# A Mamba-2 mixer on one core: the causal mask moved into the product of the differences, and the low halves of the weights moved from GpSimd to VectorE

## What was changed

The identity-times-mask product goes. The tables DS and DM take the mask into spare rows of their contraction: DM's new rows hold the mask's large negative value, DS's rows hold a step. The step differs for the two halves of a chunk's columns, so DS is kept twice, and each matrix of differences is made by two products of 256 columns instead of a mask product and a product of 512 columns each. One more small DMA a turn refreshes the second DS. The low halves of the weights are made by VectorE, for A behind `weights(A, 0)` and for B at the end of the turn. On ScalarE `keep_turned(A)` comes ahead of `silu_x(B)`.

```diff
 def load_differences(b, tile):
     for h in range(2):
         sp.dma_start(DM[8:10, :, h, :]..., csm[b, :, ds(tile, 2), h, :]).then_inc(sem("dm_loaded"), 16)
-    sp.dma_start(DS[0:8, :, :, :]..., csn[b, :, ds(tile, 2), :, :]...).then_inc(sem("dm_loaded"), 16)
+    for s in range(2):
+        sp.dma_start(DS[0:8, s, :, :, :]..., csn[b, :, ds(tile, 2), :, :]...).then_inc(sem("dm_loaded"), 16)
...
 def differences(u, h):
     if u == A and h == 0:
-        pe.wait_ge(sem("dm_loaded"), t.value(48, 48))
+        pe.wait_ge(sem("dm_loaded"), t.value(64, 64))
     pe.wait_ge(sem("m_ex"), t.head(u, h - 1))
-    pe.matmul(ps[:, BD_, :], identb[:, :], negm[:, :], start=True, stop=False)
-    pe.matmul(ps[:, BD_, :], DS[:, u, h, :], DM[:, u, h, :], start=False,
-              stop=True).then_inc(sem("m_d"), 1)
+    sides = lambda v: v.rearrange("p (c s i) -> p s c i", c=CHUNKS, s=2)
+    for s in range(2):
+        mm = pe.matmul(sides(ps[:, BD_, :])[:, s, :, :], DS[:, s, u, h, :],
+                       sides(DM[:, u, h, :])[:, s, :, :], start=True, stop=True)
+    mm.then_inc(sem("m_d"), 1)
...
         silu_x(A)
         silu_z(A)
+        keep_turned(A)
         silu_x(B)
-        keep_turned(A)
...
 # GpSimd
-    if more:
-        keep_low(t, A + 2)
     if back is not None:
         add_squares(a_)
         add_squares(b_)
-    if more:
-        keep_low(t, B + 2)
...
 # VectorE
+def keep_low(t, u):
+    dve.wait_ge(sem("m_wh"), t.at(u))
+    dve.tensor_tensor(WL[:, u % 2, :, :], WZX[:, u % 2, :, :], WH[:, u % 2, :, :].bitcast(fp32),
+                      ALU.subtract).then_inc(sem("m_wl"), 1)
...
     if fr:
         weights(A, 0)
+    if more:
+        keep_low(t, A + 2)
+    if fr:
         tap(1, B)
...
         weights(B, 0)
+    if more:
+        keep_low(t, B + 2)
```

More of the change, by code:

```diff
@@ L135, in macaron @@
         DM = sb("DM", [P, 2, 2, SEQ], f32r)
-        negm = sb("negm", [P, HALF], bf16)
         ps = ctx.enter_context(nc.psum_tensor("ps", [P, 8, HALF], fp32))
@@ L219, in macaron @@
         WH, WL = [v[:, :, 0:DK * 2 * P].rearrange("p a (k c) -> p a k c", k=DK) for v in (HH, HL)]
-        DS = ring[:, 0, 0:4 * P].rearrange("p (u h j) -> p u h j", u=2, h=2)
+        DS = ring[:, :, :].rearrange("p a c -> p (a c)")[:, 0:8 * P].rearrange("p (s u h j) -> p s u h j", s=2, u=2, h=2)
         CSH, CSL = HH[0:SH, 0, :], HL[0:SH, 0, :]
@@ L269, in macaron @@
         IND = mp.take(SEQ)
+        STEP = mp.take(2, P)
         assert mp.at <= loads_at, (mp.at, loads_at)
@@ L1042, in macaron @@
             "scalar": ["m_cv", "m_xs", "m_sz", "m_e", "m_wos", "m_wh", "m_xk", "m_sq"],
-            "vector": ["m_c1", "m_c2", "m_conv", "m_t1", "m_t2", "m_t3", "m_yg", "m_xw"],
-            "pool": ["m_ya", "m_wl"],
+            "vector": ["m_c1", "m_c2", "m_conv", "m_t1", "m_t2", "m_t3", "m_yg", "m_xw", "m_wl"],
+            "pool": ["m_ya"],
             "sync": [],
@@ L1114, in load_differences @@
                     sp.dma_start(DM[8:10, :, h, :].bitcast(fp32), csm[b, :, ds(tile, 2), h, :]).then_inc(sem("dm_loaded"), 16)
-                sp.dma_start(DS[0:8, :, :, :].rearrange("p u h j -> p (u h j)").bitcast(fp32),
-                             csn[b, :, ds(tile, 2), :, :].rearrange("r t h j -> r (t h j)")).then_inc(sem("dm_loaded"), 16)
+                for s in range(2):
+                    sp.dma_start(DS[0:8, s, :, :, :].rearrange("p u h j -> p (u h j)").bitcast(fp32),
+                                 csn[b, :, ds(tile, 2), :, :].rearrange("r t h j -> r (t h j)")
+                                 ).then_inc(sem("dm_loaded"), 16)
             for par in range(2):
@@ L1454, in close @@
                 mm.then_inc(sem("mix_ss"), 1)
+            pe.wait_ge(sem("m_xl"), 1)
             turns(pe, step, close)
@@ L1562, in mix_pool @@
         def mix_pool(pool):
-            pool.memset(DS.bitcast(fp32), 0.0)
+            pool.memset(STEP, 1.0)
             pool.memset(IND, 0.0)
@@ L1567, in mix_pool @@
             pool.wait_ge(sem("dm_step"), 1)
-            pool.memset(DS[0:10, :, :, :].bitcast(fp32), 1.0)
+            pool.affine_select(out=STEP, in_=STEP, compare_op=ALU.is_ge, fill=0.0, base=9,
+                               pattern=[[-SP, 2], [1, P]], channel_multiplier=-1)
+            halves = IND.rearrange("p (c i) -> p c i", i=SP)
+            pool.affine_select(out=halves, in_=halves, compare_op=ALU.not_equal, fill=MASKED, base=-10,
+                               pattern=[[0, 2 * CHUNKS], [-1, SP]], channel_multiplier=1)
+            pool.drain().then_inc(sem("dm_step"), 1)
+            pool.wait_ge(sem("dm_step"), 2)
+            pool.memset(STEP[0:10, :, :], 1.0)
             quarters = IND.rearrange("p (c i) -> p c i", i=P)
@@ L1573, in mix_pool @@
                 pool.drain().then_inc(sem("dm_step"), 1)
-                pool.wait_ge(sem("dm_step"), s + 2)
+                pool.wait_ge(sem("dm_step"), s + 3)
             pool.tensor_copy(DM.rearrange("p u h e -> p (u h) e"), IND.unsqueeze(1).broadcast_to([P, 4, SEQ]))
+            for s in range(2):
+                pool.tensor_copy(DS[:, s, :, :, :].rearrange("p u h j -> p (u h) j"),
+                                 STEP[:, s, :].unsqueeze(1).broadcast_to([P, 4, P]))
             pool.drain().then_inc(sem("dm_made"), 1)
@@ L1582, in mix_pool @@
             pool.wait_ge(sem("m_xl"), 1)
[L1584 to L1591, removed]
             pool.wait_ge(sem("prep_done"), 2)
@@ L1613, in step @@
                     add_squares(b_)
-                if more:
-                    keep_low(t, B + 2)
             turns(pool, step, close)
         def mix_vector(dve):
+            def keep_low(t, u):
+                dve.wait_ge(sem("m_wh"), t.at(u))
+                dve.tensor_tensor(WL[:, u % 2, :, :], WZX[:, u % 2, :, :], WH[:, u % 2, :, :].bitcast(fp32),
+                                  ALU.subtract).then_inc(sem("m_wl"), 1)
+            for par in range(2):
+                keep_low(Turn(dve, 0), par)
             dve.wait_ge(sem("prep_done"), 2)
@@ L1788, in _ @@
             pool.tensor_copy(identb[:, :], ident[:, :])
-            pool.affine_select(out=negm[:, :].rearrange("p (c i) -> p c i", i=P),
-                               in_=zerob[:, :].rearrange("p (c i) -> p c i", i=P), compare_op=ALU.is_ge, fill=MASKED,
-                               base=0, pattern=[[0, CHUNKS], [1, P]], channel_multiplier=-1)
             pool.drain().then_inc(sem("const_ready"), 1)
```

## What the kernel has to compute

```python
zxbcdt = hidden_states @ W_in
z, xbc, dt = ...
xbc = _causal_conv1d(xbc, conv_w, conv_b)          # 4 taps, then silu
dA_cs = jnp.cumsum(dt * A, axis=2)                 # within a chunk
diff = dA_cs[:, :, :, None] - dA_cs[:, :, None, :]
L = jnp.exp(jnp.where(tril, diff, -jnp.inf))
Y = jnp.einsum('bcign,bcjgn,bcijgh,bcjghp->bcighp', Cm, Bm, L, dtx)
# + states carried from earlier chunks, + D * x
yg = y * _silu(z)
yn = yg * rsqrt(mean(yg * yg) + EPS) * norm_w
return yn @ W_out
```

## The kernel as it stood

| | |
|---|---|
| median of 3 runs | 1005.59 us |
| profiled execution | 1005.52 us, span 1003.8 us |
| TensorE (PE) busy | 866.1 us, 86% |
| VectorE (DVE) busy | 801.5 us, 80% |
| ScalarE (ACT) busy | 617.4 us, 62% |
| GpSimd (POOL) busy | 306.8 us, 31% |
| low halves on GpSimd, line 1587 | 64 times, 84.3 us, 1317 ns each |
| squares added on GpSimd, line 1605 | 64 times, 83.3 us, 1301 ns each |

### One profiled run, no edit

How to read it: one execution, slowest core, us unless ns; L and a number is a source line. 1 busy time by engine, 2 the same in 40 slices (tenths; PEclk the granted TensorE clock), 3 DMA queues, 4 the chain that set the end, 5 groups by cost and what they waited for, 6 DMA issues and landing times. The chain is left out here.

```text
span 1003.8 us, 18239 instructions
## 1 busy us (share of the span) xinstructions
PE 866.1 (86%) x5344; PEld 698.6 (70%) x5344; DVE 801.5 (80%) x1296; ACT 617.4 (62%) x1058; POOL 306.8 (31%) x288
## 2 busy tenths in 40 slices
PE   4846699775986379999999999999999999999695
PEld 3744598564874157777777777877777777777484
DVE  4997922898545738999999999999999999998654
ACT  2523731443643557787778778777877877786373
POOL 2331000343664022333322233332233333222464
PEclk9978756995995689999999999999999999999798
DMA  5003540100001212222222222212222221220001
GB/s 204 1 0 74 90 58 1 63 0 1 1 0 42 54 62 72 82 75 81 69 79 82 70 82 75 84 67 76 85 69 83 74 82 68 79 72 33 1 0 42
DMA packets 71620, 58.53 MB, mean 58 GB/s; under 512 B 37344, under 2 KB 53472, under 8 KB 71456
## 3 DMA queue, kind: packets, MB, share of 16 engines
q1 hardware_dynamic: 71584, 58.08, 19.6%
HBM read 53.61 MB, written 4.46 MB: 58 GB/s over the span
## 5 line engine op out<-in xcount | busy, mean ns | idle before, releaser
L1641 DVE SCALAR_TENSOR_TENSOR arena<-ps,arena 128x511 f32<-128x511 f32 (+2 forms) x192 | 143.2, 746 | 27.6 <-ACT arena L1479 12.0
L1587 POOL TENSOR_TENSOR HL<-arena,HH 128x512 fp32r<-128x512 f32 x64 | 84.3, 1317 | 223.4 <-ACT HH L1471 181.8
L1605 POOL TENSOR_TENSOR arena<-arena 128x512 f32<-128x512 f32 x64 | 83.3, 1301 | 216.0 <-ACT arena L1520 216.0
L1660 DVE TENSOR_TENSOR arena<-arena 128x384 f32<-128x384 f32 (+2 forms) x192 | 127.3, 719 | 16.1 <-ACT arena L1515 16.1
L1404 PE MATMUL ps<-arena 128*128 128x256 f32 x512 | 127.4, 391 | 0.2 <-DVE arena L1691 0.2
L1649 DVE TENSOR_TENSOR arena<-arena 128x512 f32<-128x512 f32 x128 | 118.1, 923 | 0.0
L1485 ACT ACTIVATE arena<-ps 128x512 f32<-128x512 f32 x128 | 76.0, 594 | 66.5 <-PE ps L1369 65.0
L1349 PE MATMUL ps<-XH,HH 128*128 128x512 f32 x256 | 112.4, 439 | 3.6 <-POOL HL L1587 3.6
L425 PE MATMUL ps<-XH,ring 128*128 128x512 f32 x224 | 91.0, 406 | 17.5 <-DVE arena L519 14.2
L1404 PEld LDWEIGHTS ps<-arena 128*128 128x128 f32 x512 | 91.6, 188 | 19.7 <-issue 5.3
L1349 PE MATMUL ps<-XL,HH 128*128 128x512 f32 x256 | 100.7, 393 | 0.0
(11 more groups left out here) (218 smaller groups left out, 1893.8 us busy)
## 6 DMA issues: line engine op xcount, KB each, us to landing
arena<-in_w_zx SPq DMA_DIRECT2D x64, 256.0 KB, 3.2
arena<-cs_rows SPq DMA_DIRECT2D x64, 256.0 KB
arena<-in_w_out SPq DMA_DIRECT2D x64, 128.0 KB, 9.3
W<-in_w SPq DMA_DIRECT2D x1, 2304.0 KB, 10.3
arena<-in_w_gu SPq DMA_DIRECT2D x1, 1536.0 KB, 15.5
feature_rows<-arena SPq DMA_DIRECT2D x8, 192.0 KB, 2.6
arena<-feature_rows SPq DMA_DIRECT2D x24, 64.0 KB, 3.0
X<-in_x SPq DMA_DIRECT2D x1, 1024.0 KB, 5.7
```

Of the source, the lines that this page charges most:

```text
L1587: pool.tensor_tensor(WL[:, u % 2, :, :], WZX[:, u % 2, :, :], WH[:, u % 2, :, :].bitcast(fp32), ALU.subtract).then_inc(sem("m_wl"), 1)
L1605: pool.tensor_tensor(YA[:, back, :], YA[:, back, :], YQ[:, u % 2, :], ALU.add).then_inc(sem("m_ya"), 1)
L1641: dve.scalar_tensor_tensor(CV[:, u, s:SEQ], ps[:, BX, 0:SEQ - s], CVP[:, ds(t.tile(front, u), 1), TAPS - 1 - s:TAPS - s].squeeze(1), CV[:, ...
L1660: ins = dve.tensor_tensor(XW[:, u, lo:lo + n, :].rearrange("p c (h e) -> p c h e", h=2), blocks(XTK[:, u, 0:n * P]), D6[:, front, lo:lo + ...
```

## A guess before measuring

The prediction took TensorE, fed closely by VectorE, to bound the mixer's turns. About -0.25 us a turn over 32 turns gave -8 us, the mixer's start under 1 us: 1005.6 - 8 = 998 us, range 987 to 1008 us.

## Timing with the edit

The edit saved 1.3% of the run time.

The kernel after takes 993.42 us (992.76 to 994.40, four runs) against 1005.91 us before in the same session: a ratio of 0.9873, 95% interval 0.9853 to 0.9892. That is 12.5 us less.

A forecast was written before the change was run, and what follows sets the result against it.

The forecast's parts named there:

- TensorE sets the pace, VectorE's relief is mostly off the path.: In the mixer's turns TensorE hardly waits and bounds the time; relieving VectorE of GpSimd collisions gains some 0.2 us a turn.
- VectorE comes out about 0.4 us a turn lighter.: On VectorE each turn: two added subtractions cost 1.4 us, two GpSimd collisions costing 1.8 us go, leaving about 16.0 us.
- A pair of differences costs 0.40 to 0.50 us, so TensorE gains nothing to 0.1 us a turn.: On TensorE: four pairs a turn, each 0.40 to 0.50 us against 0.46 us before, taken as nothing to -0.1 us.
- A fourth DMA behind VectorE's low half lands later.: Rival: differences' tables land later, 0.3 us more wait in each of 32 turns, about 1012 us; slower given 0.20.
- The time, 998 us.: Whole kernel: 998 us, down from 1005.6 us, with 0.66 for faster by over 0.2%.

## Looking back

### Why the prediction was right on the time, and where two of its steps missed

The main cause: before the change two cycles were nearly equally long, one through VectorE and one through TensorE, and the change shortens both. With the low halves alone moved to VectorE the kernel took 1001.27 us, with the mask alone moved into the differences' product 999.00 us, against 1004.87 us before in that session (ratios 0.9946 and 0.9940); together they give 0.9873, 993.42 us. A turn of the loop took 17.48 us before. With the mask alone it took 17.35 us, held by VectorE; with the low halves alone 17.0 to 17.2 us where TensorE was busy all the time, and more where the tables of the differences landed late.

- **"TensorE sets the pace, VectorE's relief is mostly off the path."** The step rested on one turn of 17.13 us in which TensorE was shown busy all the time. That turn is written out between the two loops; those of the loop take 17.48 us, TensorE is shown busy for 17.20 us of them, and between 420 and 880 us it waits 5.9 us for ScalarE's copies of turned tiles. With the mask alone, which makes TensorE's list about 0.7 us a turn shorter, a turn of the loop got only 0.13 us shorter, and TensorE waited 9.2 us for VectorE's gate; so TensorE did not set the pace alone. The relief forecast, 0.2 us a turn or some 6 us, was nevertheless near in size: the low halves alone brought about 0.5% (5.4 us by the ratio, 3.6 us by the medians). With them alone TensorE was busy for 17.15 of 17.16 us in a turn in which the tables of the differences came in time; in other turns it waited for them, 6.3 us in all.

- **"VectorE comes out about 0.4 us a turn lighter."** Right: 0.52 us, with two subtractions of 0.68 us added and collisions with GpSimd taken away. The masked product that ran beside the low half took 1.58 us and now takes 0.68 us; the weighing of the tiles beside squares and the other low half took 3.13 us and now takes 2.24 us. This weighing still collides with GpSimd's squares: its three operations took 2.24 us beside them, and the same three for the turn's other unit 1.09 us without. The taps, with one operand from PSUM, were not slowed: three of them took 2.54 us beside 1.28 us of GpSimd, and 2.53 us without. This is the rule of the Trainium skill, page "SBUF — State Buffer", section "Who interferes with whom": a VectorE instruction with two SBUF inputs contends with a GpSimd instruction that reads SBUF, and issue order decides which one is blocked; with at most one SBUF input, outside the modes that use two ports, it does not contend. The trace agrees in all three places.

- **"A pair of differences costs 0.40 to 0.50 us, so TensorE gains nothing to 0.1 us a turn."** This term was mis-sized. In a running stream the pair takes 0.23 us, half of the 0.46 us of mask and difference; the first two pairs of a turn take 0.34 and 0.40 us, and the four together save about 0.7 us. The yardstick was wrong: the output products are plain float32, and the profile shows 512 matmuls on their line where the program has 256 (64 units of four), so each runs as two matmuls with a load of weights each. Eight of these with 256 columns took 1.99 us, the last one shown as 0.39 us, so they follow each other every 0.23 us. The differences are of the fp32r type, like the projections, whose 768 products are 768 matmuls and follow each other every 0.23 us with 512 columns, twice as many; half the columns is 0.115 us, and the pair 0.23 us. In the stream the second load of weights is hidden. The Trainium skill, page "TensorE: Matmul & The Clock Gate", section "Back-to-back issue gap", gives N/2.4 + 2.5 ns for an isolated product at full clock; an estimate from it is 109 ns for 256 columns, 218 ns for the pair, and the pairs in the stream come close to it with 0.23 us (granted clock 1.00 in these turns).

- **Where that 0.7 us went.** Only about 0.39 us a turn came out in all. With the mask alone TensorE waited 9.2 us for VectorE's gate: VectorE's cycle held it. With both parts TensorE waits for the tables of the differences, 13.4 us between 420 and 880 us.

- **"A fourth DMA behind VectorE's low half lands later."** The wait of this rival came, and dearer than its 0.3 us: about 0.5 us in each of 25 turns. Its reason was right in part: the low half was ready as early in the turn as before (the load that waits for it was issued 9.85 us into the turn, 9.89 us before), and the tables came late because the fourth load puts the end of their issue 0.35 us back and the turn is 0.50 us shorter. The forecast slowdown did not come, because the pairs were cheaper than the rival assumed; its sum was off too, as 0.3 us in each of 32 turns is 9.6 us and leads to 1015 us, not 1012 us, before what VectorE gives back. With the tables issued ahead of the load that waits for the low half, the kernel took 986.98 us: the late tables hid 6.4 us of the change's worth.

- **The time, 998 us.** The two errors, pairs that save 0.7 us a turn and were put at 0 to 0.1 us, and a wait for tables of 0.5 us left out of the sum, went opposite ways; that they nearly cancelled was luck. What was left put the time 4.6 us lower than forecast.

### What to carry to other kernels

Read the limit of a loop from a turn inside it, not from one that is written out at its ends, and where two engines are both nearly full, do not expect one relief alone to give the whole gain: here each gave about half. Price a new matmul by one of the same type: here a product in plain float32 ran as two matmuls, each as long as an fp32r one of twice the columns. When a turn gets shorter, look at the loads that are issued in it for the next one: their lead shrinks with it. Here a small load stood behind a subtraction it did not need.

### What the runs showed of the hardware

Two fp32r products of 256 columns, each with its own 128x128 weights, take no longer in a stream than one of 512 columns (0.23 us). Loads of 8 and 16 KB landed 6.4 to 8.4 us after the end of their issue, with a 256 KB load issued ahead of them (median 6.9 us) or behind them (8.0 us).
